# Two stacked 3x3 convolutions: one-convolution exact passes in 64x32 products, scratch laid out by chunks, output written before the residual result is added

**Profiler page.** How to read it: one execution, slowest core, us unless ns; L and a number is a source line. 1 busy time by engine, 2 the same in 40 slices (tenths; PEclk the granted TensorE clock), 3 DMA queues, 4 the chain that set the end, 5 groups by cost and what they waited for, 6 DMA issues and landing times.

```text
span 1877.1 us, 77056 instructions; the slowest of 8 cores (1850.9 to 1877.1 us)
## 1 busy us (share of the span) xinstructions
PE 1747.6 (93%) x35068; PEld 759.6 (40%) x35068; DVE 1568.8 (84%) x1001; ACT 1323.1 (70%) x1364; POOL 1366.9 (73%) x882
## 2 busy tenths in 40 slices
PE   7899999999999899989999899999999989989895
PEld 3444344443344344434443333343344444444442
DVE  4786999979887989698887987888887887987983
ACT  4555788887888688878888777777788654655551
POOL 0334789988898889977998776888886375575573
PEclk8999999999999999999999999999999999999998
DMA  6788776669666866686767988898964485785662
GB/s 182 216 246 94 119 111 98 95 101 147 98 92 97 140 98 100 102 142 96 102 92 122 182 190 166 167 191 165 194 103 84 152 268 189 251 266 202 214 228 92
DMA packets 192344, 281.24 MB, mean 150 GB/s; under 512 B 22640, under 2 KB 153872, under 8 KB 192016
## 3 DMA queue, kind: packets, MB, share of 16 engines
q0 software_dynamic: 122496, 121.65, 45.4%
q1 hardware_dynamic: 69248, 154.61, 26.4%
q10 hardware_dynamic: 272, 0.00, 0.0%
HBM read 349.47 MB, written 48.39 MB: 212 GB/s over the span
## 4 chain that ended last, share of the span: by engine, by line
PE 78%; issue 12%; POOL 7%; DMA 1%; DVE 1%; ACT 1%; POOLq 0%; ACTq 0%; SPq 0%; DVEq 0%
PE P L1077 78%; POOL ot_a L915 4%; POOL early_a L904 3%; DMA bias_a<-in_b 1%; ACT hh_a L1020 0%; DVE xl_a L1249 0%; DMA xy_a<-in_own 0%; DVE hl_a L1259 0%; ACT P L987 0%; DVE most_d_a L1292 0%; ACT xh_a L981 0%; ACT y_a L1030 0%; POOLq L912 0%; DVE yt_a L1273 0%; DVE maxes_a L1278 0%
## 5 line engine op out<-in xcount | busy, mean ns | idle before, releaser
L1077 PE MATMUL P<-x_a,w_a 64*32 64x512 f16 (+1 forms) x14736 | 1224.0, 382 | 30.4 <-issue 28.5
L1077 PE MATMUL P<-hh_a,w_a 64*64 64x512 f16 (+1 forms) x10944 | 1138.3, 383 | 30.9 <-issue 22.5
L938 POOL TENSOR_TENSOR early_a<-y_a 128x1024 f16<-128x1024 f16 x456 | 865.5, 1905 | 204.2 <-ACT y_a L1030 165.4
L1077 PEld LDWEIGHTS P<-hh_a,w_a 64*64 64x64 f16 (+1 forms) x10944 | 420.1, 98 | 685.7 <-issue 427.0
L1292 DVE TENSOR_REDUCE most_d_a<-early_a 128x1 f32<-128x2048 f16 x228 | 520.4, 2283 | 107.7 <-POOL early_a L938 107.3
L1024 ACT ACTIVATE hh_a<-P,bias_a 128x1024 f16<-128x1024 f32 x400 | 445.6, 1114 | 233.8 <-PE P L1077 232.4
L1284 DVE TENSOR_REDUCE most_x_a<-x_a 128x1 f32<-128x2048 f16 x232 | 528.3, 2279 | 0.5
L1077 PEld LDWEIGHTS P<-x_a,w_a 64*32 64x32 f16 (+1 forms) x14736 | 472.9, 97 | 90.7 <-issue 46.3
L1030 ACT ACTIVATE y_a<-P,bias_a 128x1024 f16<-128x1024 f32 x456 | 507.8, 1113 | 0.0
L904 POOL TENSOR_TENSOR early_a<-yt_a 128x1024 f32<-128x1024 f32 x64 | 124.2, 1942 | 281.7 <-DVE yt_a L1273 181.9
L1077 PE MATMUL P<-hh_a,wh_a 64*64 64x512 f16 (+1 forms) x1536 | 263.4, 387 | 11.3 <-DVE hl_a L1259 8.0
(11 more groups left out here) (108 smaller groups left out, 1178.1 us busy)
## 6 DMA issues: line engine op xcount, KB each, us to landing
x_a<-in_x POOLq DMA_DIRECT2D x232, 512.0 KB, 6.2
xt_a<-in_x SPq DMA_DIRECT2D x72, 512.0 KB, 6.8
xy_a<-in_own SPq DMA_DIRECT2D x64, 512.0 KB, 8.0
out<-ot_a SPq DMA_DIRECT2D x64, 512.0 KB, 4.1
rt_a<-rr_scratch SPq DMA_DIRECT2D x40, 512.0 KB, 8.7
y_scratch<-yt_a SPq DMA_DIRECT2D x16, 512.0 KB, 10.1
ot_a<-y_scratch SPq DMA_DIRECT2D x16, 512.0 KB, 7.6
rr_scratch<-xt_a SPq DMA_DIRECT2D x64, 64.0 KB, 6.3
```

What stands on the lines that cost most here:

```text
L938: nc.gpsimd.tensor_tensor(out=d16[:, u.m % DC, :, :], in0=y[:, :, 1:W + 1], in1=y[:, :, 0:W], op=ALU.subtract).then_inc(bd_done, 1)
L1077: mm = nc.tensor.matmul(P[to, :], kernel[rows, :], src[rows, :], start=first, stop=last, skip_group_check=True)
```

**Starting point.**

| what | value |
|---|---|
| median of 3 runs | 1872.81 us (1863.03 to 2010.0) |
| profiled execution, its own time | 1878.94 us |
| its span on the slowest core | 1877.1 us (cores: 1850.9 to 1877.1) |
| TensorE matmul busy | 1747.6 us, 93% |
| VectorE busy | 1568.8 us, 84% |
| ScalarE busy | 1323.1 us, 70% |
| GpSimd busy | 1366.9 us, 73% |
| chain that ended last | PE 78%, issue 12%, POOL 7% |
| GpSimd add into ot (L915) | 48 of 3095 ns |
| mean granted TensorE clock, slowest core | 0.982 |

**Computes.**

```python
# x: 16 images, 16 channels, 512 x 512, f32
out = relu(conv3x3(x, w1) + b1)
y   = conv3x3(out, w2) + b2 + x
y_left = y shifted right by one column (zero first)
d   = y - y_left
amax = abs(d).max()                 # over the whole batch
x1  = part_quant1(d, amax, 8)       # rounded to a power-of-two step
# blocks of 8x8 pixels: each channel of image 0 is fitted, in the least-squares sense,
# by channels 0, 1 and a constant; where the fit's loss <= 10 it replaces the data
rr  = where(loss <= 10, fitted, data)      # 1 x 16 x 512 x 512, image 0 only
return rr + y_left                  # rr is broadcast over the 16 images
```

**Patch.** A pass with one convolution (or one and a tip) is issued in 64x32 products: first the middle rows (4 products a term, in 4 of the 8 parts of the array), then the rows towards either side (4 products, in the same parts) interleaved with the tails from the next tile (4 products, in the other parts). y is stored straight to the output by SyncE after every exact step, held or not; once that store has landed GpSimd issues a DMA from the fitted result in DRAM to the output in DRAM that adds. The adds on GpSimd and VectorE, their buffers, the loads of the fitted result and the scratch of held results are gone; yt has four buffers instead of three. The scratches of differences and of the base channels are laid out by chunk of 128 columns: the differences are stored in four DMAs for each half instead of one, and the loads of a chunk read longer stretches.

```diff
+ADD_AFTER = 4
+
+
+XR, XYR, XS, HC, YR, DR = 5, 3, 5, 6, 4, 2
...
-        p.ab_scr = p.dram("ab_scratch", [2, OWN, W], BF16)
+        p.ab_scr = p.dram("ab_scratch", [2, NW, OWN, CW], BF16)
...
     def load_base(self, sp):
-        for ch in range(2):
-            sp.dma_start(self.db[:, ch, :, :], self.d_own[ch].rearrange("h (g w) -> g h w", w=GW)).then_inc(self.b_in, 16)
+        for n in range(NW):
+            for ch in range(2):
+                sp.dma_start(self.db[BASES * n:BASES * n + BASES, ch, :, :],
+                             self.d_own[n][ch].rearrange("h (g w) -> g h w", w=GW)).then_inc(self.b_in, 16)
 
     def store_base(self, sp):
         sp.wait_ge(self.b_quant, 1)
-        for ch in range(2):
-            sp.dma_start(self.p.ab_scr[ch].rearrange("h (g w) -> g h w", w=GW), self.ab[:, ch, :, :]
-                         ).then_inc(self.b_stored, 16)
+        for n in range(NW):
+            for ch in range(2):
+                sp.dma_start(self.p.ab_scr[ch, n].rearrange("h (g w) -> g h w", w=GW),
+                             self.ab[BASES * n:BASES * n + BASES, ch, :, :]).then_inc(self.b_stored, 16)
...
-        cols = slice(k * CW, (k + 1) * CW)
-        sp.dma_start(self.cd[:, k % 2, :, :], self.d_own[:, :, cols]).then_inc(self.c_in, 16)
+        sp.dma_start(self.cd[:, k % 2, :, :], self.d_own[k]).then_inc(self.c_in, 16)
         for ch in range(2):
-            of = self.p.ab_scr[ch:ch + 1, :, cols].broadcast_to([C, OWN, CW])
+            of = self.p.ab_scr[ch:ch + 1, k].broadcast_to([C, OWN, CW])
             sp.dma_start(self.ca[:, ch, :, :], of).then_inc(self.c_in, 16)
 
...
-    y_scr = p.dram("y_scratch", [HELD, 128, 2, W])
-    d_scr = p.dram("d_scratch", [C, OWN, W])
+    d_scr = p.dram("d_scratch", [C, NW, OWN, CW])
...
-    ot = sb("ot", [128, OR, 2, W])
-    rt = sb("rt", [128, RR, 2, W])
...
-            sp.dma_start(y_scr[u.o], yt[:, u.o % YR, :, 0:W]).then_inc(held[u.o % YR], 16)
+            sp.dma_start(p.out[u.pair, u.b], yt[:, u.o % YR, :, 0:W]).then_inc(stored[u.o % YR], 16)
...
-                sp.dma_start(d_scr[:, row:row + BLOCK, :].rearrange("c r w -> r c w"),
-                             diff[64 * half:64 * half + 64, i, 0, :]).then_inc(d_stored[i], 16)
+                for n in range(NW):
+                    sp.dma_start(d_scr[:, n, row:row + BLOCK, :].rearrange("c r w -> r c w"),
+                                 diff[64 * half:64 * half + 64, i, 0, n * CW:n * CW + CW]).then_inc(d_stored[i], 16)
...
-        def load_final(v):
-            u, i = plan.outs[v], v % 2
-            if v >= 2:
-                sp.wait_ge(f_stored[i], v // 2 * 16)
-            else:
-                fit.all_stored(sp)
-                for s in range(YR):
-                    sp.wait_ge(held[s], held_in(s))
-            sp.dma_start(ot[:, i, :, :], y_scr[v]).then_inc(f_in[i], 16)
-            sp.dma_start(rt[:, i, :, :], rr_scr[u.b]).then_inc(f_in[i], 16)
-
-        def store_final(v):
-            u = plan.outs[v]
-            sp.wait_ge(f_done, v + 1)
-            sp.dma_start(p.out[u.pair, u.b], ot[:, v % 2, :, :]).then_inc(f_stored[v % 2], 16)
-
...
-            if 0 <= u < N and steps[u].o is not None and not steps[u].held and steps[u].s % 2 == 0:
-                load_result(steps[u])
             u = t - LAG - 2
             if 0 <= u < N and steps[u].o is not None:
-                if steps[u].held:
-                    hold(steps[u])
-                else:
-                    store(steps[u])
+                store(steps[u])
...
         def add_result(u):
-            i, n = u.o % OR, result(u)
-            pool.wait_ge(y_done, u.o + 1)
-            pool.wait_ge(r_in[n % RR], 16 * (n // RR + 1))
-            if u.o - OR >= HELD:
-                pool.wait_ge(stored[i], stores_upto(plan.outs[u.o - OR]))
-            else:
-                pool.wait_ge(f_stored[i], HELD // 2 * 16)
-            nc.gpsimd.tensor_tensor(out=ot[:, i, :, :], in0=yt[:, u.o % YR, :, 0:W], in1=rt[:, n % RR, :, :],
-                                    op=ALU.add).then_inc(added, 1)
+
+            if u.o == 0:
+                fit.all_stored(pool)
+            pool.wait_ge(stored[u.o % YR], stores_upto(u))
+            pool.dma_start(p.out[u.pair, u.b].rearrange("p i w -> p (i w)"), rr_scr[u.b].rearrange("p i w -> p (i w)"),
+                           accum_op=ALU.add, max_dma_last_dim=2 * W).then_inc(added, 16)
...
-                if not steps[u].held:
-                    add_result(steps[u])
+            u = t - LAG - ADD_AFTER
+            if 0 <= u < N and steps[u].o is not None and not steps[u].held:
+                add_result(steps[u])
+            if (v := fit_at.final(t, 0)) is not None:
+                add_result(plan.outs[v])
...
+            alone = tip or (v is None and z_exact) or (u is None and y_exact)
...
+            def y_tail_a(j):
+                kernel = w_of(y_terms, j, CONV2, NEXT)
+                product(LOWER, Q1, ya, kernel, h_of(j, 0, 1), last=j == ny - 1)
+                product(UPPER, Q3, ya, kernel, h_of(j, 0), last=j == ny - 1)
+
+            def y_tail_b(j, done=None):
+                kernel = w_of(y_terms, j, CONV2_TURNED, NEXT)
+                product(LOWER, Q0, yb, kernel, h_of(j, 1, 1), last=j == ny - 1, done=done)
+                product(UPPER, Q2, yb, kernel, h_of(j, 1), last=j == ny - 1, done=done)
+
+            def z_tails(j, done=None):
+                kernel = w_of(z_terms, j, CONV1, NEXT)
+                product(UPPER, Q1, za, kernel, x_of(j, 0), last=j == nz - 1, done=done if not more else None)
+                if more:
+                    product(LOWER, Q3, za, kernel, x_of(j, 0, 1), last=j == nz - 1)
+                product(UPPER, Q0, zb, kernel, x_of(j, 1), last=j == nz - 1, done=done)
+                if more:
+                    product(LOWER, Q2, zb, kernel, x_of(j, 1, 1), last=j == nz - 1, done=done)
+
...
+            def y_front(j):
+                done = front if j == ny - 1 else None
+                kernel = w_of(y_terms, j, CONV2, MIDDLE)
+                product(UPPER, Q1, ya, kernel, h_of(j, 0), done=done)
+                product(LOWER, Q3, ya, kernel, h_of(j, 0), done=done)
+                kernel = w_of(y_terms, j, CONV2_TURNED, MIDDLE)
+                product(UPPER, Q0, yb, kernel, h_of(j, 1), done=done)
+                product(LOWER, Q2, yb, kernel, h_of(j, 1), done=done)
+
+            def y_back(j):
+                kernel = w_of(y_terms, j, CONV2, TIP_A)
+                product(UPPER, Q0, ya, kernel, h_of(j, 0), last=j == ny - 1)
+                product(LOWER, Q2, ya, kernel, h_of(j, 0), last=j == ny - 1)
+                kernel = w_of(y_terms, j, CONV2_TURNED, TIP_B)
+                product(UPPER, Q1, yb, kernel, h_of(j, 1), last=j == ny - 1)
+                product(LOWER, Q3, yb, kernel, h_of(j, 1), last=j == ny - 1)
+
+            def z_front(j):
+                done = front if j == nz - 1 else None
+                kernel = w_of(z_terms, j, CONV1, MIDDLE)
+                product(LOWER, Q1, za, kernel, x_of(j, 0), done=done)
+                product(UPPER, Q3, za, kernel, x_of(j, 0), done=done)
+                product(LOWER, Q0, zb, kernel, x_of(j, 1), done=done)
+                product(UPPER, Q2, zb, kernel, x_of(j, 1), done=done)
+
+            def z_back(j):
+                kernel = w_of(z_terms, j, CONV1, TIP_A)
+                product(LOWER, Q0, za, kernel, x_of(j, 0), last=j == nz - 1)
+                product(UPPER, Q2, za, kernel, x_of(j, 0), last=j == nz - 1)
+                kernel = w_of(z_terms, j, CONV1, TIP_B)
+                product(LOWER, Q1, zb, kernel, x_of(j, 1), last=j == nz - 1)
+                product(UPPER, Q3, zb, kernel, x_of(j, 1), last=j == nz - 1)
+
+            def z_tip(j):
+                done = z_conv if j == nz - 1 else None
+                product(LOWER, Q0, za, w_of(z_terms, j, CONV1, TIP_A), x_of(j, 0), last=j == nz - 1, done=done)
+                product(LOWER, Q1, zb, w_of(z_terms, j, CONV1, TIP_B), x_of(j, 1), last=j == nz - 1, done=done)
+
+            if alone:
+                terms = max(nz, ny)
+                for j in range(terms):
+                    if v is not None:
+                        y_front(j)
+                    if whole:
+                        z_front(j)
+                    if tip:
+                        z_tip(j)
+                next_tiles()
+                for j in range(2):
+                    y_back(j) if v is not None else z_back(j)
+                pe.wait_ge(front, fronts + 4)
+                for j in range(terms):
+                    if j + 2 < terms:
+                        y_back(j + 2) if v is not None else z_back(j + 2)
+                    if v is not None:
+                        y_tail_a(j)
+                        y_tail_b(j, done=y_conv if j == ny - 1 else None)
+                    else:
...
-                if j < nz and tip:
-                    end = z_conv if j == nz - 1 else None
```

(127 more changed lines are left out.)

16 lines of the change are left out of this document (2 added, 14 removed).

**After the run.** Run time went up by 4.7%.

The changed kernel took 1957.5 us (1954.8 to 1998.7), the kernel before 1871.4 us: the ratio is 1.047, with a 95% interval from 1.042 to 1.052. The change made the kernel slower by 4.7%. In one of its four executions the cores of one die ran at a lower granted clock; 1998.7 is that one, and ratios leave such executions out.

What follows compares the result with a forecast made beforehand. TensorE, VectorE and transfers were taken to share the limit in the exact steps after the sweep. The terms 22 + 12 + 5 - 6 - 2 - 1 gave 30 us less, to 1842 us; range 1812 to 1878 us.

Steps and rivals of the forecast that it cites:

- The price of an adding DMA: Exact steps after the sweep: each adding DMA takes 2.5 us of all engines, against 0.8 for the half load replaced.
- The half load of 0.8 us: Exact steps after the sweep: each adding DMA replaces a half load that took 0.8 us of all engines.
- The rival: Adding DMA takes 5 us of all engines, transfers about 9 us a pass: 1925 us; slower by over 2%: 0.13.
- A share below 100% taken as harmless: Exact steps after the sweep: adding DMAs bring the hardware queue's share from 72% to near 95%, giving back some 6 us.
- VectorE's split freed by the missing add: Exact steps after the sweep: without GpSimd's add the split falls from 1984 ns to some 1.2 us, gaining 12 us.
- Single passes in 64x32 products: Thirteen passes behind the sweep and five before save 2.0 us each, 30 us at most; taken as 22 us.
- the caution that VectorE would hold some of them: Some passes with a tip would be held by VectorE, so 22 us was taken instead of 30 at most.
- the 4 us taken for that part: Five single passes before the sweep, the first three waiting for inputs: 4 us of the 30 us at most.
- Sixteen VectorE adds and their loads fewer during the sweep: During the sweep: the sixteen VectorE adds and their loads go, gaining 5 us.
- The end: At the end: a store and an issue on GpSimd precede the last reduction instead of the add, costing 2 us more.

**Why the prediction was wrong.**

The main cause of the measured slowdown is the time that the 48 adding DMAs behind the sweep take of the DMA engines. Each took 4.9 us of all 16 engines, which were 0.67 busy in the kernel before and full in the changed one. With these 48 alone put back to adds on GpSimd the kernel took 1825.7 us; with all 64 left out, 1788.9 us; with plain copies in place of all 64, 1871.5 us; as changed, 1957.5 us; before, 1871.4 us.

**The price of an adding DMA: wrong, and this step failed.** The prediction took 2.5 us of all engines for each, a guess that no row stood behind, and named 5 us as the strongest way to a slower kernel, with 1925 us. The trace shows 4.9 us. In the kernel before, 27 loads of x, one for each pass, were issued in the 200 us: 7.4 us a pass, of which the engines were busy for 0.67 x 7.4 = 5.0 us. In the changed kernel a pass took 9.1 us (22 loads in 200 us), and the engines were busy all of it: 4.9 us with loads and stores and 4.4 us with adding DMAs (20 in 22 passes). The half load of 0.8 us that was saved did not show, because loads and stores went slower beside the adding DMAs, 3.4 us of all engines for a MB instead of 3.0. So 4.9 us is itself the price among full engines; during the sweep, where they had room, it comes to an estimated 3.6 us, which is still above 2.5. The rival had the cause and still fell 32 us short. Two costs that it did not name are about as large: one stop of 25 to 33 us between two yt, where a pass takes some 9, and an end that is 17 us longer. In both GpSimd, which works in order, stood behind late stores and issues (for 24.6 us of the stop the trace names no cause). The one term that could turn the sign was the one without a measurement, and it got too small a chance. The Trainium skill, "DMA: Bandwidth & Descriptors", section "SDMA does more than copy", tells that adding is done by units inline with the data stream. From that sentence alone one could take an add to cost what a copy does; here the measurement decides: 2.2 us for a copy, 4.9 us for an add.

**A share below 100% taken as harmless: wrong.** The prediction reckoned a share near 95% to give back 6 us. With plain copies in place of the adding DMAs, each at 2.2 us and so below the 2.5 us that the prediction took, the share was 0.87 (1550 to 1750 us) and the kernel took 1871.5 us, 83 us more than without any of these transfers. So even at the price that it assumed, the prediction would have stood some 30 us above its sum of 1842 us. Loads then land in 9.8 us instead of 6.0 (the residual input), TensorE waits for them and its granted clock falls to 0.93 from 0.99. More transfers cost time well ahead of full engines. How much of the 83 us comes from their issues on GpSimd was not tried.

**VectorE's split freed by the missing add: wrong.** The prediction took VectorE to be back to back behind the sweep, and its split into xl to fall from 1984 ns to some 1200 ns once GpSimd's add of 3302 ns was gone, worth 12 us. But VectorE was busy for 122 us of 140 in the stretch that it read (1600 to 1740 us), and TensorE for 134. With neither adds nor adding DMAs the split still took 1901 ns, as this group of that kernel shows (1550 to 1750 us; busy us, mean ns, idle before):

```profile
L1253 DVE SCALAR_TENSOR_TENSOR xl_a<-xt_a,xh_a 128x1024 f16<-128x1024 f32 x30 | 57.0, 1901 | 0.0
```

In the timeline of the changed kernel one sees what slows it. First a split beside GpSimd's difference, then one beside nothing but a DMA issue:

```profile
1645.99 1.89 POOL L851 TENSOR_TENSOR early_a<-yt_a 128x1024 f32<-128x1024 f32 x1 [3.83 <-DVE yt_a L1277]
1647.08 1.88 DVE L1256 SCALAR_TENSOR_TENSOR xl_a<-xt_a,xh_a 128x1024 f16<-128x1024 f32 x1
...
1587.92 2.03 POOL L859 DMA_DIRECT2D out<-rr_scratch  x2
1588.33 1.22 DVE L1256 SCALAR_TENSOR_TENSOR xl_a<-xt_a,xh_a 128x1024 f16<-128x1024 f32 x1
```

The difference starts when yt is done and the split comes one short operation later, so they meet in every full pass, add or no add. The Trainium skill, "SBUF — State Buffer", section "Who interferes with whom", says that a VectorE instruction with two SBUF inputs contends with a GpSimd instruction that reads SBUF. The rows agree: the split (both inputs in SBUF) takes 1.88 us instead of 1.22, while the operation just ahead of it, of whose two inputs one is in PSUM, takes its usual 1.23 us beside the same difference. A gain of the size forecast was there by another way: with 64x32 passes alone the stretch from the first yt behind the sweep to the last took 345.8 us (median of the cores), and with neither adds nor adding DMAs 331.5. What gave it (a transfer less, no add on GpSimd, the fourth y buffer) was not tried apart.

**Single passes in 64x32 products: right, and larger than taken.** The prediction took 22 us. A pass with z alone went from 6.3 to 4.4 us: in the changed kernel its 108 products begin at 1589.59 us and end at 1594.01. With this part alone the kernel took 1844.0 us, 32 us less than the 1876.2 us beside it. By the median of the eight cores 23 us of it lie behind the sweep (345.8 for 369.0), close to the 26 us that 13 such passes can give, so the caution that VectorE would hold some of them was hardly needed; the first yt behind the sweep comes 13 us earlier, more than the 4 us taken for that part.

**Sixteen VectorE adds and their loads fewer during the sweep: right in direction, too small.** The prediction took 5 us. With 64x32 passes alone the ratio is 0.983; with direct stores, chunk scratch and adding DMAs for these sixteen as well it is 0.974, so they are worth another 0.8%, some 15 us, although the sixteen adding DMAs themselves cost something: without any adding DMA the first yt behind the sweep comes another 16 to 19 us earlier. How much of the 15 us is the layout by chunks was not tried apart.

**The end: wrong size.** The prediction took 2 us for a store and an issue ahead of the last reduction. In the changed kernel GpSimd stood behind late stores and issues, and the reduction began 27.8 us after the last yt:

```profile
1917.03 1.23 DVE L1277 SCALAR_TENSOR_TENSOR yt_a<-P,xy_a 128x1024 f32<-128x1024 f32 x1 [1.24 <-PE P L1024]
...
1931.58 3.10 POOL L859 DMA_DIRECT2D out<-rr_scratch  x3 [10.40 <-issue]
1944.84 0.40 POOL L887 PARTITION_ALL_REDUCE whole<-parts  x1 [10.16 <-issue]
```

Before, that distance was 11.4 us (1858.11 to 1869.47), and without the adding DMAs, with the same wait for the store, 9.3 us. The place in GpSimd's order is cheap when a store lands in 3.5 us and dear when it lands in 17.

**What to carry to other kernels.**

When a change moves work from an engine to a DMA, sum the time of all DMA engines for one pass, in the stage where it acts, and set it against the pass: here 5.0 us of 7.4 were taken, and there was no room for 4.9 more. An adding DMA from DRAM to DRAM is to be priced from a measurement, not as a copy; where no row has it, the range has to reach to the case in which it fills the engines. Where transfers have room (here, during the sweep) the same adding DMAs cost some 1.2 us of the kernel's time each and the rest of the change outweighed it, so a change can be kept for one stage and undone for the other. And where an engine that works in order has to wait for a transfer, look at what stands behind that wait: here a difference and a reduction, for one stop of 25 to 33 us and an end 17 us longer.

**What the runs showed of the hardware.**

- An adding DMA of 512 KB from DRAM to DRAM took 4.9 us of all 16 engines where these were full, and went in packets of 1 KB; a plain copy of the same bytes on the same queue took 2.2 us, in packets of 3.6 KB. Within the sweep, with the queue at 87% and 79%, the estimates are 3.6 and 1.8 us. Rows of 1 KB that stand 256 bytes apart in the destination left the copy at 2.0 us.
- 64 plain copies, which raised the DMA share behind the sweep from 0.66 to 0.87, cost 83 us, 1.3 us for each. A load of 512 KB landed in 6.0 us at a share of 0.66, in 9.8 us at 0.87 and in 21.3 us with full engines.
- Loads of x that arrive as f16 in packets of 1 KB took 0.113 us of one engine for a packet, 3.7 us of all 16 for 512 KB.
- Beside GpSimd's subtraction VectorE's split of two SBUF operands took 1.88 us instead of 1.22; beside a DMA issue on GpSimd it took 1.22.
- Eight 64x32 products in the eight parts of TensorE's array and their weight loads kept the pace of one slot of 0.216 us a term, so twelve products a term cost two slots: 18 slots are 3.9 us for nine terms, and a pass took 4.4 us from its first product to the end of its last.
